# Attention steps written out, and an expert stage that ends in finished rows of the output

## The diff under test

- The attention steps of all engines are written out (no loop), and the three score banks of PSUM go round without the padding that ended a turn of the loop.
- A row of the sorted table is 257 words wide, not 129: the normalised token, its residual (x1 + x2, added on GpSimd ahead of the scatter), and its number.
- The roots between attention and experts are taken on VectorE by an integer start and three Newton steps, no longer by ScalarE's Sqrt.
- The experts take 35 tiles, with 16 row buffers, written out. VectorE adds the residual straight from the down product's PSUM bank and takes the moments of the row; the roots are taken for four tiles at once, in pieces of five operations behind each tile. GpSimd (for the last three tiles VectorE) normalises the rows and scatters them to the output; rows that pad a tile have numbers beyond the output and are left out by the bounds check. The second table, its loads and the last stage are gone.

```diff
 DFF = 512
 FT = DFF // P
 EPS = 1e-5
-TILES = NB * KT + NE
+TILES = NB * KT + NE - 1
+SLOTS = 16
 REGION = NB * T + P
 ROWS = NE * REGION + NE * P
-DI = D + 1
+DR = 2 * D + 1
+ROOT_START = float(0xDF3759DF)
...
-        h_sorted = nc.dram_tensor("h_sorted", (ROWS, DI), F32, kind="Internal").ap()
-        y_rows = nc.dram_tensor("y_rows", (NB * T + 2 * NE * P, D), F32, kind="Internal").ap()
+        h_sorted = nc.dram_tensor("h_sorted", (ROWS, DR), F32, kind="Internal").ap()
 
         x_v = x.rearrange("b (p r) d -> b p r d", r=CH)
-        out_v = out.rearrange("b (p r) d -> b p r d", r=CH)
+        out_rows = out.rearrange("b t d -> (b t) d")
...
-        RING = []
         TURNS = NEU // 2
         AT_MAX, AT_OUT0, AT_OUT1 = 1, 2, 7
-        for i in range(TURNS):
-            RING += [4 * i, 4 * i + 1, 4 * i + 2, 4 * i + 3]
-            RING += {AT_MAX: [MAXIMA], AT_OUT0: [OUT_0], AT_OUT1: [OUT_1]}.get(i, [])
-        RING += [None] * (-len(RING) % 3)
-        assert len(RING) % 3 == 0
-
-        AFTER_0, AFTER_1 = RING[RING.index(OUT_0) - 1], RING[RING.index(OUT_1) - 1]
-
-        def ring_bank(what):
-            return 5 + RING.index(what) % 3
+        PLACES = []
+        for n in range(4 * NB):
+            for i in range(TURNS):
+                PLACES += [(n, 4 * i + c) for c in range(4)]
+                if i == AT_MAX and n > 0:
+                    PLACES.append((n, MAXIMA))
+                if i == AT_OUT0 and n > 1:
+                    PLACES.append((n, OUT_0))
+                if i == AT_OUT1 and n > 1:
+                    PLACES.append((n, OUT_1))
+        PLACE = {p: i for i, p in enumerate(PLACES)}
+        AFTER_0, AFTER_1 = 4 * AT_OUT0 + 3, 4 * AT_OUT1 + 3
+
+        def ring_bank(n, what):
+            return 5 + PLACE[n, what] % 3
...
-            rows = [sp.value_load(tile_row[0:1, k:k + 1], min_val=0, max_val=ROWS - P) for k in range(4)]
             sp.wait_ge(s_zero, 16)
             sp.wait_ge(s_tail, 16 * NE)
             for u in range(2):
                 sp.wait_ge(s_scat[u], 16 * 2 * CH)
-            for k in range(4):
-                sp.dma_start(h_row[k][:, :], h_sorted[bass.ds(rows[k], P), :]).then_inc(s_hrow[k], 16)
-
-            def load_tile(k, slot):
-                sp.wait_ge(s_tT, k - 3)
-                sp.wait_ge(s_id, k - 3)
-                row = sp.value_load(tile_row[0:1, bass.ds(k, 1)], min_val=0, max_val=ROWS - P)
-                sp.dma_start(h_row[slot][:, :], h_sorted[bass.ds(row, P), :]).then_inc(s_hrow[slot], 16)
-
-            with sp.Fori(1, TILES // 4) as m:
-                for j in range(4):
-                    load_tile(4 * m + j, j)
-
-
-            for k in range(4):
-                sp.wait_ge(s_yst[k], tile_turn(TILES - 4 + k, k))
-            for i in range(2):
-                for u in range(2):
-                    b = 2 * i + u
-                    if i > 0:
-                        sp.wait_ge(s_yg[u], 16 * i)
-                    sp.dma_start(yg[:, b, :, :], y_rows[b * T:(b + 1) * T, :].rearrange("(p r) d -> p r d", r=CH)
-                                 ).then_inc(s_yg[u], 16)
-
-
-            with sp.Fori(0, 2) as i:
-                for u in range(2):
-                    sp.wait_ge(s_res[u], i + 1 + RES_CREDIT)
-                    sp.wait_ge(s_resa[u], i + 1 + RES_CREDIT)
-                    sp.dma_start(out_v[2 * i + u], zz[u][:, :, 0:D]).then_inc(s_out[u], 16)
-            for u in range(2):
-                sp.wait_ge(s_out[u], 32 + OUT_CREDIT)
+            for k in range(TILES):
+                row = sp.value_load(tile_row[0:1, k:k + 1], min_val=0, max_val=ROWS - P)
+                if k >= SLOTS:
+                    sp.wait_ge(s_tT, k - SLOTS + 1)
+                    sp.wait_ge(s_yr, k - SLOTS + 1)
+                    sp.wait_ge(s_yst[k % SLOTS], loaded(k - SLOTS))
+                sp.dma_start(h_row[k % SLOTS][:, :], h_sorted[bass.ds(row, P), :]).then_inc(s_hrow[k % SLOTS], 16)
+
+
+            for k in range(TILES - SLOTS, TILES):
+                sp.wait_ge(s_yst[k % SLOTS], loaded(k))
...
-            with pe.Fori(1, NB) as b:
-                for g in range(HG):
-                    step(4 * b + g, b, g)
+            for n in range(1, 4 * NB):
+                step(n, n // HG, n % HG, tail=(n > 1))
...
+            turn_tile(0)
+            for k in range(TILES + 2):
+                if k < TILES:
+                    up(k)
+                if k + 1 < TILES:
+                    turn_tile(k + 1)
+                if 0 < k <= TILES:
+                    turn_activations(k - 1)
+                if k > 1:
+                    down(k - 2)
...
-                    if at == AT_P[b] + 4:
-                        act.wait_ge(s_varc, b + 1)
-                        A(scc[b % 2][:, 0, :], mvc[b % 2][:, :, 1], ACT.Sqrt, bias=eps_t[:, 0:1]).then_inc(s_sdc, 1)
...
-            A(table_c[:, 1:2], eps_t[:, 0:1], ACT.Sqrt)
-            with act.Fori(0, 2) as i:
-                for u in range(2):
-                    act.wait_ge(s_varf[u], i + 1)
-                    A(scc[u][:, 0, :], mvc[u][:, :, 1], ACT.Sqrt, bias=eps_t[:, 0:1]).then_inc(s_sdf[u], 1)
-                    act.wait_ge(s_nb[u], i + 1)
-                    act.wait_ge(s_out[u], 16 * i + OUT_CREDIT)
-                    for r in range(CH // 2, CH):
-                        last = A(zz[u][:, r, 0:D], x2[u][:, r, :], ACT.Identity, scale=scc[u][:, 1, r:r + 1],
-                                 bias=hvc[u][:, 0, r:r + 1])
-                    last.then_inc(s_resa[u], 1)
...
+            def inverse_root(y, var, half, t):
+
+                chain.link(V.tensor_scalar(half, var, EPS, None, ALU.add))
+                chain.link(V.tensor_scalar(y.bitcast(U32), half.bitcast(U32), 1, None, ALU.logical_shift_right))
+                V.tensor_scalar(half, half, 0.5, None, ALU.mult)
+                chain.link(V.tensor_scalar(y.bitcast(U32), y.bitcast(U32), -1.0, ROOT_START, ALU.mult, ALU.add))
+                for _ in range(3):
+                    chain.link(V.tensor_tensor(t, y, y, ALU.mult))
+                    chain.link(V.tensor_tensor(t, t, half, ALU.mult))
+                    chain.link(V.scalar_tensor_tensor(out=y, in0=t, scalar=1.5, in1=y, op0=ALU.subtract, op1=ALU.mult))
+
+            def moments(u):
                 for r in range(CH):
                     last = V.bn_stats(stc[u][:, r, :], x2[u][:, r, :])
                 chain.link(last)
-                merge_halves(mvc[u], stc[u], hvc[u]).then_inc(signal, 1)
-
-            def normal(u, signal, slots=CH):
-
-                chain.link(V.reciprocal(scc[u][:, 1, :], scc[u][:, 0, :]))
-                if slots < CH:
-
-                    V.scalar_tensor_tensor(out=hvc[u][:, 0, :], in0=mvc[u][:, :, 0], scalar=-1.0,
-                                           in1=scc[u][:, 1, :], op0=ALU.mult, op1=ALU.mult).then_inc(s_nb[u], 1)
-                for r in range(slots):
+                chain.link(merge_halves(mvc[u], stc[u], hvc[u]))
+
+            def normal(u, signal):
+                inverse_root(scc[u][:, 1, :], mvc[u][:, :, 1], hvc[u][:, 0, :], hvc[u][:, 1, :])
+                for r in range(CH):
...
-            def keep_numbers(k, s4, first=False):
-                dve.wait_ge(s_hrow[s4], tile_turn(k, s4))
-                if not first:
-                    dve.wait_ge(s_yst[s4], tile_turn(k, s4) - 16)
-                V.tensor_copy(y_id[s4][:, :], h_row[s4][:, D:DI].bitcast(U32)).then_inc(s_id, 1)
-
-            def copy_y(k, s4, first=False):
+            def add_residual(k):
+
+                slot = k % SLOTS
                 dve.wait_ge(s_yy, k + 1)
-                if not first:
-                    dve.wait_ge(s_yst[s4], tile_turn(k, s4) - 16)
-                V.tensor_copy(y_row[s4][:, :], ps[:, 7, 0:D]).then_inc(s_yr, 1)
-
-            for k in range(8):
-                weigh_values(k, k % 2, first=(k < 2))
-                keep_numbers(k, k % 4, first=(k < 4))
+                if k >= SLOTS:
+                    dve.wait_ge(s_row, k - SLOTS + 1)
+                V.tensor_tensor(sum_row[:, slot, :], ps[:, 7, 0:D], h_row[slot][:, D:2 * D], ALU.add
+                                ).then_inc(s_yr, 1)
+                dve.wait_ge(s_yr, k + 1)
+                chain.link(V.bn_stats(st_row[:, slot, :], sum_row[:, slot, :]))
+                V.bn_aggr(mv_row[:, slot, :], st_row[:, slot, :]).then_inc(s_mom, 1)
+
+            def root_step(group, i):
+
+                at = slice(group[0] % SLOTS, group[0] % SLOTS + len(group))
+                y, half, t = root_row[:, at], half_row[:, at], try_row[:, at]
+                if i == 0:
+                    dve.wait_ge(s_mom, group[-1] + 1)
+                    chain.link(V.tensor_scalar(half, mv_row[:, at, 1], EPS, None, ALU.add))
+                elif i == 1:
+                    chain.link(V.tensor_scalar(y.bitcast(U32), half.bitcast(U32), 1, None, ALU.logical_shift_right))
+                elif i == 2:
```

(203 more changed lines are left out.)

144 lines of the change are left out of this document (49 added, 95 removed).

## The program it belongs to

```python
# x: (4, 1024, 128) float32; a state-space mixer, then 16-head causal attention,
# then a mixture of 4 experts (one chosen for each token), each with its residual
x = layernorm(x + mixer(x))
y = x + attention(layernorm(x, ln1_w, ln1_b))        # conv, q/k/v, rope, softmax, proj
h = layernorm(y, ln2_w, ln2_b)
expert_idx = argmax(h @ router_w, axis=-1)
for e in range(4):
    gate_raw, value = split(h @ expert_wv[e])        # 128 -> 512 + 512
    m = silu(gate_raw) * value @ expert_proj[e]      # 512 -> 128
    out = out + where(expert_idx == e, m, 0)
x = layernorm(x + (y + out))                         # the FFN branch adds its input once more
```

## Baseline

| | before |
|---|---|
| median of three runs | 933.49 us |
| the profiled execution, its own time | 933.82 us |
| its span in the trace | 932.0 us |
| TensorE matmul busy | 763.8 us (82%) |
| VectorE busy | 610.0 us (65%) |
| ScalarE busy | 426.8 us (46%) |
| GpSimd busy | 140.7 us (15%) |
| 210 to 640 us (attention): TensorE busy | 415.6 of 430 us |
| 790 to 890 us (experts): TensorE busy | 100.0 of 100 us, granted clock 1.00 |
| 890 to 932 us (the end): TensorE busy | 5.74 of 42 us |

### Its profile

The page is one execution under the profiler, slowest core; times in us unless marked ns, Lnnn a source line. Parts: engine busy times, 40 slices in busy tenths (PEclk is TensorE's granted clock), DMA queues, the critical chain, the costliest instruction groups (busy, mean ns, idle before and its releaser), DMA issues.

```text
span 932.0 us, 18707 instructions
## 1 busy us (share of the span) xinstructions
PE 763.8 (82%) x6121; PEld 449.9 (48%) x6122; DVE 610.0 (65%) x1347; ACT 426.8 (46%) x575; POOL 140.7 (15%) x133
## 2 busy tenths in 40 slices
PE   2666966588999999989999989999797725999940
PEld 1642842345545555545445545555454523666630
DVE  4667667487888888877888868888423461333326
ACT  2110112503666666665666646666635312555523
POOL 5103312200000000000000000000032353232342
PEclk9988977755999999999999989999967757999985
DMA  4012203502146221122112211200000011111133
GB/s 135 1 45 75 105 0 107 174 36 47 30 90 115 50 48 31 24 50 49 34 20 47 50 37 23 42 3 3 2 21 9 18 43 50 40 42 42 40 106 92
DMA packets 26302, 46.06 MB, mean 49 GB/s; under 512 B 5664, under 2 KB 19024, under 8 KB 24176
## 3 DMA queue, kind: packets, MB, share of 16 engines
q1 hardware_dynamic: 23792, 39.48, 18.6%
q0 software_dynamic: 2176, 4.48, 1.5%
q10 hardware_dynamic: 256, 1.05, 0.3%
HBM read 28.59 MB, written 15.49 MB: 47 GB/s over the span
## 4 chain that ended last, share of the span: by engine, by line
PE 67%; DVE 12%; issue 9%; ACT 4%; POOL 2%; ACTq 2%; DMA 2%; SPq 1%; DVEq 0%; POOLq 0%
PE ps L772 14%; PE ps L824 13%; PE ps L797 7%; PE ps L988 7%; PE ps L640 6%; PE ps L782 5%; DVE mx L1372 5%; PE ps L1006 4%; PE ps L804 3%; PE ps L714 2%; DVE mxb L1372 2%; POOL h_sorted L1651 2%; PE ps L874 1%; ACTq L498 1%; DVE hc L1330 1%
## 5 line engine op out<-in xcount | busy, mean ns | idle before, releaser
L1134 ACT ACTIVATE pT<-ps 128x1024 f32<-128x1024 f32 (+1 forms) x320 | 283.4, 939 | 188.1 <-PE ps L804 129.3
L1372 DVE TENSOR_REDUCE mx<-ps 128x1 f32<-128x512 f32 (+2 forms) x448 | 266.1, 647 | 70.5 <-PE ps L782 47.1
L772 PE MATMUL ps<-ks,qs 64*128 64x512 f32 (+3 forms) x768 | 210.0, 447 | 28.3 <-issue 11.5
L772 PEld LDWEIGHTS ps<-ks,qs 64*128 64x128 f32 x768 | 102.7, 198 | 168.7 <-DVE mx L1372 98.1
L824 PE MATMUL ps<-pT,vs 128*32 128x512 f32 (+3 forms) x1536 | 163.3, 514 | 0.1
L797 PE MATMUL ps<-qs,ks 64*128 64x512 f32 (+3 forms) x768 | 131.4, 396 | 4.3 <-ACT pT L1134 4.3
L1372 DVE TENSOR_REDUCE mxb<-ps 128x2 f32<-128x256 f32 (+2 forms) x192 | 106.8, 598 | 18.0 <-PE ps L782 11.8
L782 PE MATMUL ps<-mask_q,half_b 64*128 64x128 bf16 (+1 forms) x768 | 90.1, 255 | 0.0
L797 PEld LDWEIGHTS ps<-qs,ks 64*128 64x128 f32 x768 | 71.9, 193 | 20.5 <-issue 10.0
L1627 POOL COPY vs<-v_all 128x288 f32 (+1 forms) x16 | 7.2, 455 | 453.3 <-PE ps L824 453.2
L988 PE MATMUL ps<-w_exp,hT_t 128*128 x144 | 69.5, 606 | 1.5 <-ACT hT_t L1171 1.5
(11 more groups left out here) (189 smaller groups left out, 803.1 us busy)
## 6 DMA issues: line engine op xcount, KB each, us to landing
qs<-q_parts SPq DMA_DIRECT2D x60, 128.0 KB
ks<-k_parts SPq DMA_DIRECT2D x120, 64.0 KB
q_parts<-part SPq DMA_DIRECT2D x8, 512.0 KB
k_parts<-part SPq DMA_DIRECT2D x8, 512.0 KB
h_row<-h_sorted SPq DMA_DIRECT2D x36, 64.5 KB, 1.8
xt<-in_L_attn_x_dram SPq DMA_DIRECT2D x4, 512.0 KB, 4.5
w_exp<-in_L_ffn_expert_wv_dram SPq DMA_DIRECT2D x4, 512.0 KB, 9.9
yg<-y_rows SPq DMA_DIRECT2D x4, 512.0 KB, 4.1
```

Source lines behind the costliest of these rows:

```text
L772: last = mm(ps[:, ring_bank(2 * k + r), a * nk:(a + 1) * nk], qs[g][rows(h, KZ), h // 2, t * P:(t + 1) * P], ks[g][rows(h, KZ), h // 2, k0 ...
L1134: A(pT[k % 4][:, 0:w].rearrange("p (r q) -> p r q", r=2), ps[:, pair:pair + 2, 0:w // 2], ACT.Exp, scale=SCALE).then_inc(s_ex, 1)
L1372: V.tensor_reduce(to[:, heads[0] % 2, at:at + m, col], ps[:, ring_bank(idx), 0:m * nk].rearrange("p (h k) -> p h k", h=m), AX_X, ALU.max). ...
```

## On the chip

Run time went down by 3.0%.

The kernel after takes 904.83 us (median of four runs, 902.64 to 907.01) beside 932.17 us before; the ratio is 0.9704, with a 95% interval of 0.9661 to 0.9746.

The account below looks back on a forecast made before the run. Three stages with differing limits, attention and experts bound by TensorE: 933.5 - 9.6 - 3 - 3.2 - 19 = 898.7 us, put at 897 for a little more won where TensorE waited for ScalarE's tables; range 887 to 908.

Parts of the forecast that it names:

- two back edges of the loop: Attention on TensorE: each jump back costs 4.8 us, so writing out two gives about -9.6 us.
- The stretch between attention and experts: Roots there: three table-load pairs leave ScalarE (-5 us), VectorE's 13-operation chain adds 2; net -3 us, wider rows free.
- One tile of the experts less: Expert stage: stays bound by TensorE, one tile less gives -3.2 us; VectorE's added work fits its idle time.
- The end: After the last sum: moments 1.4 us, GpSimd's rows and scatters 11.4, landing and end 3.5; -19 us beyond the tile.
- The other side: Experts and attention: GpSimd contends with VectorE, tiles take 4.2 us, unrolled attention stalls on instructions; 945 us, slower given 0.02.

## Looking back

### Why the prediction was right, and in which steps it was wrong

The forecast was a faster kernel at 897 us, between 887 and 908; it took 904.83. The direction and the range held, but three of the four terms were off, and that the sum stayed within the range is partly luck: the attention gave 11.4 us more than forecast, for reasons that the forecast did not name, and the stretch behind it and the end gave 8.8 and 6.7 us less.

**The main cause is the attention.** In the traces of before and after it is 21.0 of the 30.1 us by which the span is shorter. With the attention alone changed, the old kernel went from 934.2 to 915.6 us (ratio 0.9799, interval 0.9737 to 0.986), 18.8 of the 27.6 us; with the attention alone put back, the new kernel was 15.6 us slower by the medians. The step of the prediction that gave attention -9.6 us for two back edges of the loop named the right mechanism and missed its other parts:

- The jumps. The traces of before have 33.93 and 34.20 us across the back edges, beside 28.97: some 10 us, as forecast. In the new kernel with the loops back the same jumps cost 3.6 and 5.0 us. At the first jump of the old kernel TensorE stood 2.21 us without any wait that the profile shows, and ScalarE 3.96 us waiting for TensorE. The page "Runtime: NRT & Kernel Launch" of the Trainium skill, section "Instruction fetch mechanics", says that a taken branch whose target is not in the window already fetched waits for the fetch. The trace agrees with it, though no run here shows the fetch itself. The standstill is less than half of the price. Behind it TensorE's granted clock was 0.50, the lower of its two levels (1.2 and 2.4 GHz), for some 6 to 7 us, where it had been 1.00; with the steps written out it was 1.00 from 240 to 600 us. An estimate from these rows: 6.5 us at half the clock cost some 3.2, and with 2.2 us of standing that is 5.4, beside 5.0 and 5.2 measured. The jump of 3.6 us is the one behind which the clock was low for only some 3 us. The jumps of the short expert loop showed nothing: 3.16 us from tile to tile before, 3.15 after.
- The banks, which the prediction left out. The three score banks went round in 45 places of which 43 were used, and fewer in the first two steps. At an unused place TensorE has one bank less to go on with, and it waits for VectorE to free one: 0.43 us once in a step, and not at all without the padding. With the padding put back into the written-out steps, a step took 29.07 us instead of 28.73, the first step 2.1 us more, and the kernel was 8.1 us slower by the medians, some 6 by the trace.
- The start. Attention began 3.7 us earlier (its first product at 173.38 instead of 177.08 us); ScalarE, which ends the work before it, issued its 12 staging transfers in 8.5 instead of 15.9 us. A second profile of the old kernel had 14.9 us again. It is unexplained: the new kernel with the loops back did not lose it.

**The stretch between attention and experts: -3 us forecast, +5.8 measured.** Here the step itself failed: the price of moving the roots to VectorE. The reasoning was that three pairs of table loads leave ScalarE, and that a chain of 13 linked operations, estimated at 2.7 us and measured at 2.5, would replace waits of VectorE of some 4 us in three batches. In the old kernel those waits were 3.91, 0.45 and 3.98 us, so that the second batch had none to fill. From the sum to the normalised rows the first batch won 1.05 us. The second and third took 9.27 and 9.32 us instead of 7.44 and 8.04. The last, where no table had to be loaded, cost 2.0 us more, 6.35 instead of 4.35, as forecast. Together that is 4 us more, where 3 less were forecast.

The second and third batch both hold a stall of VectorE: an operation of eight elements a partition that takes 0.17 us elsewhere took 3.08 and 2.90 us, and ended with GpSimd's add of 2.4 us. In the old kernel the second batch had such a stall too, while the third's add, 728.25 to 730.61 us, fell into VectorE's wait for ScalarE's root (726.30 to 730.28) and so cost nothing. That wait had been hiding the other engine's turn at the memory. The page "SBUF — State Buffer" of the Trainium skill, section "SBUF: two separate sides", says that certain operations of VectorE, those with two inputs in SBUF among them, and those of GpSimd share a pair of ports under an exclusive lock, held for a whole instruction. The trace agrees in that VectorE goes on when the add has ended (709.51 and 709.47 us in the third batch); the held operation's record begins 0.5 us before the add's, so the order in which the two asked is not shown.

How much of this reaches the time is less sure than 5.8 us sounds. With the old roots this stretch took 110.9, 112.7 and 114.2 us in three traces, with the new chain 113.2, 114.2, 116.4 and 116.8 in four. With ScalarE's Sqrt put back and all else as after, it took 112.9 us, and the kernel 898.4 us, 7.5 less by the medians. What differs in every pair of traces is the 2.0 us of the last batch, and what follows the last scatter: from its start to the first load it is 3.5 to 3.9 us in five kernels with the rows twice as wide, which the forecast charged nothing for, and 2.7, 2.7 and 3.4 in three profiles with the narrow ones, so some 1 us may be theirs. Between the first batch's sum and the last's, where the first batch's gain counts too, the chain shows no loss over all: 77.6, 78.6, 81.1 and 81.1 us with it, and 78.5, 79.3, 80.3 and 81.2 with Sqrt.

What moves that part is TensorE's granted clock as well. Where it turns, routes and projects just before the last sum, in 712 to 725 us, it was 0.50 of full, the lower of its two levels, after a stretch in which TensorE had been busy 3.47 of 8 us, and in the same work of the old kernel (733 to 744 us) 0.69; the router's products took 3.42 us instead of 1.91. The change is not the cause of that: a second profile of the old kernel had 0.50 and 3.41 us too. From the third sum to the last, two traces with Sqrt took 20.5 and 20.6 us, with a granted clock of 0.74 and 0.75 in the last 12 us, and two 22.5 and 22.9 at 0.50; with the chain two took 22.2 at 0.64, and two 23.8 and 23.9 at 0.50. So the lower clock costs some 2 us there, and the chain, with its stall, some 1 to 1.7.

**One tile of the experts less: -3.2 us forecast, -3.1 measured.** TensorE stayed the bound, as forecast. VectorE's sum, moments and root steps fitted into its idle time, and GpSimd kept up.

**The end: -19 us forecast, -12.3 measured.** The chain was named rightly: last sum, moments, four rows of the eighth group of tiles normalised and scattered by GpSimd, three more scatters. Its sizes were too small, and it left out that GpSimd comes to it late. A row takes GpSimd some 2.72 us, not 1.9: 0.79 to normalise, 0.8 until the scatter behind it starts, 1.06 for the scatter, 0.06 until the next. At that pace the seventh group's last row was just done, at 881.35, when the eighth's roots had been ready since 880.10, which adds 1.3 us. And from the last scatter's end to the end of the span it is 5.8 us, not the 3.5 which had been an estimate for landing and end. These make 3.3, 1.3 and 2.3 us, the 6.7 that were missing within rounding. With the eighth group's rows normalised on VectorE, which needs 1.24 us for all four, the last scatter came 5.8 us earlier and the span ended 5.8 us earlier: GpSimd's chain alone sets the end.

The other side that the prediction named, 945 us by tiles at 4.2 us through contention and an attention that stalls on its own instructions, did not come: 3.15 us a tile, and 28.73 us in each of thirteen written-out steps in a row.

### What to carry to other kernels

A round of buffers should have a slot only for what is really used: here two empty places in 45, put in so that a turn of the loop closes, cost a wait of 0.43 us in every step, and written-out steps paid twice, once in the jumps and once in such padding. A pause of TensorE is to be priced with the clock behind it: 2.2 us of standing cost 3.6 to 5.2. Before work is moved into an engine's idle time, look at each wait by itself and at what its neighbour does in that time: one of three waits was not there, and another hid a collision over the shared memory path. A stretch that differs by 3 us between traces of one program cannot price a step of 2 us; its parts can. At an end without TensorE, price GpSimd by the whole period of its rows, with the gap between an operation and the scatter that reads its result, not by busy times.

### What the runs showed of the hardware that was not expected

- The same loop's jump cost between 3.6 and 5.2 us, by how long the granted clock stayed at 0.50 behind some 2.2 us of standing, while the jump of the short loop over four tiles showed nothing.
- On GpSimd a scatter behind its own producer starts 0.8 us after it ends, and a scatter behind a scatter 0.30 us after; the scatter with the bounds check takes 1.06 us behind such an operation and 0.98 behind another scatter.
- ScalarE's issue of 12 transfers took 8.5 to 9.4 us in some of these kernels and 12 to 16 in others, though that part of the program is the same in all of them, and two profiles of one kernel agreed.
- The granted clock in the first 20 us of the experts was 0.97 or 0.98 in five profiles and 0.81 to 0.84 in three (the padded banks, Sqrt back, and attention alone). These three took 2.3 to 2.5 us more from the first silu to the last.
